# Seven steps change places in a merged list of two streams, and the second pass runs without GpSimd

### Which function is being tuned?

```python
# layer 0: two dense layers, each with a batch norm over all 8192 rows
h = relu(batchnorm((A_hat @ x) @ W1.T + b1))      # 256 -> 512
out = batchnorm(h @ W2.T + b2)                    # 512 -> 256
# layer 1: Chebyshev convolution, attention with 4 heads under a mask, MLP, three layer norms
# layer 2: two graph convolutions, then four LSTMs over windows of 1, 2, 3 and 4 nodes
for p in (1, 2, 3, 4):
    last = lstm_last(Wih[p-1], Whh[p-1], bih[p-1], bhh[p-1], windows(h, p))
    h = h.at[:, last_node_of_each_window(p), :].set(last)
# layer 3: graph attention with a softmax over neighbours
```

### What does the change do?

In the second pass ScalarE applies the batch norm's scale and shift to the first quarter of a tile, VectorE to the other three; ScalarE then casts to fp16 with Relu, and VectorE takes the maximum with zero in the subtraction. GpSimd has no copy left. The affine part of a tile is issued ahead of the casts of the tile before. In the third pass seven steps take other places in the list.

```diff
 ORDER = """
-gcn1 norm_y mix1 turn_y inp0 cell0 norm_l0 hid0 inp1 cell1 cheb hid1 conv norm_g1 inp2 cell2 hid2 inp3 turn_x1
-cell3 hid3 pack3 q x1_bias k inp4 cell4 hid4 v scores exps inp5 cell5 hid5 turn_probs inp6 cell6 hid6 pack4 attend inp7
-cell7 hid7 inp8 cell8 hid8 inp9 attn_out cell9 hid9 inp10 norm_g2 cell10 hid10 turn_x2 turn_state norm_l2
-x2_bias mlp_up gelu_split xa_bias turn_xc mlp_down norm_g3 gat norm_l1 gat_exps turn_xb turn_att gcn0 gat_mix
-mix0 norm_l3
+norm_y gcn1 mix1 turn_y inp0 cell0 hid0 norm_l0 inp1 cell1 cheb hid1 conv inp2 cell2 norm_g1 hid2 inp3 turn_x1 cell3
+hid3 pack3 q x1_bias k inp4 cell4 hid4 v scores exps inp5 cell5 hid5 turn_probs inp6 cell6 hid6 pack4 attend inp7
+cell7 hid7 attn_out inp8 cell8 hid8 norm_g2 inp9 cell9 hid9 inp10 turn_x2 cell10 hid10 turn_state norm_l2 x2_bias
+mlp_up gelu_split turn_xc xa_bias mlp_down norm_g3 gat norm_l1 gat_exps turn_xb turn_att gcn0 gat_mix mix0 norm_l3
 """.split()
...
             @block.scalar
-                def relu(s, r, i):
+                def affine(s, r, i):
                     act.wait_ge(h_in[i][s], r * 16 + 16)
+                    nc.scalar.activation(hid[i][s][:, 0, :], hid[i][s][:, 0, :], ACT.Identity, bias=bn1[:, 1, 0:1],
+                                         scale=bn1[:, 0, 0:1]).then_inc(aff_act[s], 1)
+
+                def high(s, r, i):
+                    act.wait_ge(o_ps[s], r * 2 + i + 1)
                     for m in range(HT):
-                        nc.scalar.activation(hid[i][s][:, m, :], hid[i][s][:, m, :], ACT.Relu, bias=bn1[:, 1, m:m + 1],
-                                             scale=bn1[:, 0, m:m + 1]).then_inc(rel[s], 1)
+                        if m == 0:
+                            act.wait_ge(aff_act[s], r * 2 + i + 1)
+                        else:
+                            act.wait_ge(aff_dve[s], (r * 2 + i) * (HT - 1) + m)
+                        nc.scalar.activation(hl[s][m // KT][:, 0, m % KT, :], hid[i][s][:, m, :], ACT.Relu)\
+                            .then_inc(rel_hi[s], 1)
...
                 with act.Fori(0, ROUNDS // 2 - 1) as r:
-                    for s in range(STREAMS):
-                        relu(s, r, 1)
-                        out_bias(s, r * 2 + 1)
-                    for s in range(STREAMS):
-                        relu(s, r + 1, 0)
-                        out_bias(s, r * 2 + 2)
+                    affine(1, r, 1)
+                    high(0, r, 1)
+                    out_bias(0, r * 2 + 1)
+                    affine(0, r + 1, 0)
+                    high(1, r, 1)
+                    out_bias(1, r * 2 + 1)
+                    affine(1, r + 1, 0)
+                    high(0, r + 1, 0)
+                    out_bias(0, r * 2 + 2)
+                    affine(0, r + 1, 1)
+                    high(1, r + 1, 0)
+                    out_bias(1, r * 2 + 2)
...
             @block.gpsimd
-                def high(s, n, i):
-                    pool.wait_ge(o_ps[s], n)
-                    for m in range(HT):
-                        pool.wait_ge(rel[s], n * HT - (HT - 1 - m))
-                        nc.gpsimd.tensor_tensor(hl[s][m // KT][:, 0, m % KT, :], hid[i][s][:, m, :],
-                                                zero[:, 0:1].broadcast_to([P, TILE]), ALU.add).then_inc(rel_hi[s], 1)
...
             @block.vector
-                def low(s, n, i):
+                def affine(s, r, i):
+                    dve.wait_ge(h_in[i][s], r * 16 + 16)
+                    for m in range(1, HT):
+                        nc.vector.tensor_scalar(hid[i][s][:, m, :], hid[i][s][:, m, :], bn1[:, 0, m:m + 1],
+                                                bn1[:, 1, m:m + 1], ALU.mult, ALU.add).then_inc(aff_dve[s], 1)
+
+                def low(s, r, i):
                     for m in range(HT):
-                        dve.wait_ge(rel_hi[s], n * HT - (HT - 1 - m))
-                        nc.vector.tensor_tensor(hl[s][m // KT][:, 1, m % KT, :], hid[i][s][:, m, :],
-                                                hl[s][m // KT][:, 0, m % KT, :], ALU.subtract).then_inc(rel_lo[s], 1)
+                        dve.wait_ge(rel_hi[s], (r * 2 + i) * HT + m + 1)
+                        nc.vector.scalar_tensor_tensor(hl[s][m // KT][:, 1, m % KT, :], hid[i][s][:, m, :], 0.0,
+                                                       hl[s][m // KT][:, 0, m % KT, :], ALU.max, ALU.subtract)\
+                            .then_inc(rel_lo[s], 1)
...
```

More of the change, by code:

```diff
@@ L79 @@
 FIRST_HALF = """
-norm_y turn_y norm_l0 cheb conv norm_g1 turn_x1 q x1_bias k v scores exps turn_probs attend attn_out norm_g2
-turn_x2 x2_bias mlp_up gelu_split xa_bias mlp_down norm_g3 norm_l1 turn_xb gcn0 mix0
+norm_y turn_y norm_l0 cheb conv norm_g1 turn_x1 q x1_bias k v scores exps turn_probs attend attn_out norm_g2 turn_x2
+x2_bias mlp_up gelu_split xa_bias mlp_down norm_g3 norm_l1 turn_xb gcn0 mix0
 """.split()
 ORDER = """
-gcn1 norm_y mix1 turn_y inp0 cell0 norm_l0 hid0 inp1 cell1 cheb hid1 conv norm_g1 inp2 cell2 hid2 inp3 turn_x1
-cell3 hid3 pack3 q x1_bias k inp4 cell4 hid4 v scores exps inp5 cell5 hid5 turn_probs inp6 cell6 hid6 pack4 attend inp7
-cell7 hid7 inp8 cell8 hid8 inp9 attn_out cell9 hid9 inp10 norm_g2 cell10 hid10 turn_x2 turn_state norm_l2
-x2_bias mlp_up gelu_split xa_bias turn_xc mlp_down norm_g3 gat norm_l1 gat_exps turn_xb turn_att gcn0 gat_mix
-mix0 norm_l3
+norm_y gcn1 mix1 turn_y inp0 cell0 hid0 norm_l0 inp1 cell1 cheb hid1 conv inp2 cell2 norm_g1 hid2 inp3 turn_x1 cell3
+hid3 pack3 q x1_bias k inp4 cell4 hid4 v scores exps inp5 cell5 hid5 turn_probs inp6 cell6 hid6 pack4 attend inp7
+cell7 hid7 attn_out inp8 cell8 hid8 norm_g2 inp9 cell9 hid9 inp10 turn_x2 cell10 hid10 turn_state norm_l2 x2_bias
+mlp_up gelu_split turn_xc xa_bias mlp_down norm_g3 gat norm_l1 gat_exps turn_xb turn_att gcn0 gat_mix mix0 norm_l3
 """.split()
@@ L637, in psems @@
                 return [pctx.enter_context(nc.semaphore(f"{name}_{s}")) for s in range(STREAMS)]
-            rel, rel_hi, rel_lo, o_ps, o_out, o_stats, o_stored = (
-                psems(n) for n in ("rel", "rel_hi", "rel_lo", "o_ps", "o_out", "o_stats", "o_stored"))
+            aff_act, aff_dve, rel_hi, rel_lo, o_ps, o_out, o_stats, o_stored = (
+                psems(n) for n in ("aff_act", "aff_dve", "rel_hi", "rel_lo", "o_ps", "o_out", "o_stats", "o_stored"))
             hid = [first_hid, [pool_mem[s][:, 0:HT * TILE].rearrange("p (m n) -> p m n", m=HT) for s in range(STREAMS)]]
@@ L694, in _ @@
                     nc.scalar.activation(small[:, 40 + s:41 + s], ident[:, 0:1], ACT.Copy).then_inc(o_out[s], 1)
-                for s in range(STREAMS):
-                    relu(s, 0, 0)
-                with act.Fori(0, ROUNDS // 2 - 1) as r:
-                    for s in range(STREAMS):
-                        relu(s, r, 1)
-                        out_bias(s, r * 2 + 1)
-                    for s in range(STREAMS):
-                        relu(s, r + 1, 0)
-                        out_bias(s, r * 2 + 2)
-                for s in range(STREAMS):
-                    relu(s, ROUNDS // 2 - 1, 1)
+                affine(0, 0, 0)
+                affine(1, 0, 0)
+                high(0, 0, 0)
+                affine(0, 0, 1)
+                high(1, 0, 0)
+                with act.Fori(0, ROUNDS // 2 - 1) as r:
+                    affine(1, r, 1)
[10 more added lines that the diff above has]
+                    out_bias(1, r * 2 + 2)
+                affine(1, ROUNDS // 2 - 1, 1)
+                for s in range(STREAMS):
+                    high(s, ROUNDS // 2 - 1, 1)
                     out_bias(s, ROUNDS - 1)
@@ L746, in out_stat @@
                     st.then_inc(o_stats[s], 1)
-                for s in range(STREAMS):
[L750 to L759, removed]
+                affine(0, 0, 0)
+                affine(1, 0, 0)
+                low(0, 0, 0)
+                affine(0, 0, 1)
+                low(1, 0, 0)
+                with dve.Fori(0, ROUNDS // 2 - 1) as r:
+                    affine(1, r, 1)
+                    low(0, r, 1)
+                    out_stat(0, r * 2)
+                    affine(0, r + 1, 0)
+                    low(1, r, 1)
+                    out_stat(1, r * 2)
+                    affine(1, r + 1, 0)
+                    low(0, r + 1, 0)
+                    out_stat(0, r * 2 + 1)
+                    affine(0, r + 1, 1)
+                    low(1, r + 1, 0)
+                    out_stat(1, r * 2 + 1)
+                affine(1, ROUNDS // 2 - 1, 1)
+                for s in range(STREAMS):
+                    low(s, ROUNDS // 2 - 1, 1)
                     out_stat(s, ROUNDS - 2)
```

### What did one profiled run look like?

How to read it: one execution, slowest core, us unless ns; L and a number is a source line. 1 busy time by engine, 2 the same in 40 slices (tenths; PEclk the granted TensorE clock), 3 DMA queues, 4 the chain that set the end, 5 groups by cost and what they waited for, 6 DMA issues and landing times.

```text
span 2532.4 us, 54063 instructions
## 1 busy us (share of the span) xinstructions
PE 2138.2 (84%) x20579; PEld 1722.8 (68%) x20579; DVE 1705.4 (67%) x4498; ACT 1284.4 (51%) x3083; POOL 394.3 (16%) x302
## 2 busy tenths in 40 slices
PE   8979569798988889797979798888979797979786
PEld 5633358686777768685868677776868586867675
DVE  6779456767676676757676767667675767676743
ACT  4656235464545546464645454554636454645443
POOL 0049111111111110111111111111111111111100
PEclk9989779898999999998989899999999899989997
DMA  7866100000000000000000000000000000000000
GB/s 262 280 231 234 42 9 2 18 10 2 27 2 26 2 27 2 26 2 27 2 6 22 1 28 2 26 2 27 2 26 2 27 2 20 8 2 10 1 9 9
DMA packets 37894, 92.54 MB, mean 37 GB/s; under 512 B 2544, under 2 KB 27120, under 8 KB 33392
## 3 DMA queue, kind: packets, MB, share of 16 engines
q1 hardware_dynamic: 37616, 88.86, 10.4%
HBM read 55.29 MB, written 33.55 MB: 35 GB/s over the span
## 4 chain that ended last, share of the span: by engine, by line
PE 50%; DVE 24%; ACT 8%; issue 7%; POOL 0%; DVEq 0%; DMA 0%; ACTq 0%; POOLq 0%
PE ps L249 15%; PE ps L251 14%; PE ps L250 14%; DVE t L1445 3%; DVE stats L1411 3%; DVE pool_mem L1594 3%; DVE t L1454 2%; ACT hl_a L1216 1%; ACT pool_mem L1269 1%; PE ps L962 1%; PE ps L992 1%; DVE x L1436 1%; ACT hl_a L1276 1%; PE ps L1086 1%; PE ps L1039 1%
## 5 line engine op out<-in xcount | busy, mean ns | idle before, releaser
L1261 ACT ACTIVATE pool_mem<-ps,lstm_b 128x128 f32<-128x128 f32 (+2 forms) x1248 | 434.4, 410 | 412.9 <-PE ps L251 387.1
L249 PE MATMUL ps<-hl_a,w_hi 128*128 128x256 f16 (+2 forms) x1984 | 469.4, 259 | 58.1 <-DVE hl_a L1605 28.4
L250 PE MATMUL ps<-hl_a,w_hi 128*128 128x256 f16 (+2 forms) x1984 | 468.4, 259 | 0.0
L251 PE MATMUL ps<-hl_a,w_lo 128*128 128x256 f16 (+2 forms) x1984 | 468.4, 259 | 0.0
L1348 POOL TENSOR_TENSOR rstd<-ve,nhalf 128x4 f32<-128x4 f32 x112 | 119.9, 1070 | 1538.6 <-DVE ve L1430 1538.6
L249 PE MATMUL ps<-pool_mem,w_hi 128*128 128x128 f16 (+2 forms) x1536 | 313.2, 234 | 22.1 <-DVE pool_mem L1599 21.9
L251 PE MATMUL ps<-pool_mem,w_lo 128*128 128x128 f16 (+2 forms) x1536 | 312.8, 234 | 0.0
L250 PE MATMUL ps<-pool_mem,w_hi 128*128 128x128 f16 (+2 forms) x1536 | 312.8, 234 | 0.0
L249 PE MATMUL ps<-hl_b,w_hi 128*128 128x168 f16 (+1 forms) x1024 | 277.8, 283 | 5.0 <-DVE hl_b L1605 3.8
L250 PE MATMUL ps<-hl_b,w_hi 128*128 128x168 f16 (+1 forms) x1024 | 277.5, 283 | 0.0
L251 PE MATMUL ps<-hl_b,w_lo 128*128 128x168 f16 (+1 forms) x1024 | 276.5, 282 | 0.0
(11 more groups left out here) (219 smaller groups left out, 4954.9 us busy)
## 6 DMA issues: line engine op xcount, KB each, us to landing
xa<-in_x SPq DMA_DIRECT2D x32, 512.0 KB, 5.8
h_scratch<-pool_mem SPq DMA_DIRECT2D x16, 1024.0 KB, 4.3
pool_mem<-h_scratch SPq DMA_DIRECT2D x16, 1024.0 KB, 6.3
pool_mem<-in_wpack SPq DMA_DIRECT2D x16, 704.0 KB, 4.1
o_scratch<-act_in SPq DMA_DIRECT2D x16, 512.0 KB, 5.8
act_in<-o_scratch SPq DMA_DIRECT2D x16, 512.0 KB, 5.4
out<-xb SPq DMA_DIRECT2D x16, 512.0 KB, 3.5
row<-in_rows SPq DMA_DIRECT2D x1, 1408.0 KB, 10.2
```

The lines of the kernel that those rows point to most:

```text
L249: nc.tensor.matmul(o, l[0], r[0], start=first, stop=False, skip_group_check=True)
L250: nc.tensor.matmul(o, l[0], r[1], start=False, stop=False, skip_group_check=True)
L251: return nc.tensor.matmul(o, l[1], r[0], start=False, stop=last, skip_group_check=True)
L1261: op = nc.scalar.activation(gates[s][:, g, m * w:(m + 1) * w], ps[s][:, g, m * w:(m + 1) * w], ACT.Tanh, bias=lstm_b[:, bias:bias + 1], sc ...
```

### How fast was the old version?

| What | Value |
|---|---|
| time, median | 2532.68 us |
| profiled execution, its span | 2534.21 us, 2532.4 us |
| busy in the span: TensorE, VectorE, ScalarE, GpSimd | 84%, 67%, 51%, 16% |
| busy from 200 to 220 us (second pass): TensorE, VectorE, ScalarE, GpSimd | 18.68, 20.00, 13.69, 18.22 us |
| two tiles of one stream, second pass: starts of VectorE's first subtraction | 186.00 and 198.07 us |
| load of a hidden tile of 1 MB, issue to landing, median | 6.3 us |
| half a round of the third pass, by norm_l2 on VectorE | 1012.96 to 1148.24 us |

### Faster or slower?

The edit cost 0.89% of the run time.

After the change the kernel takes 2555.3 us (median of four runs, 2549.97 to 2556.17) against 2532.77 before: a ratio of 1.0089, 95% interval 1.0071 to 1.0107. It is slower by 22.5 us. The profiled execution took 2554.56 us, its span is 2552.8 us. The second pass became faster, the third lost more than that.

The account below looks back on a forecast made before the run. It took VectorE to bound the second pass: 8 us won there less 2 for the longer start, 6 us less, then 3 us more in the third pass, from 2532.77 to likeliest 2529.5 us, range 2512 to 2547.

Parts of the forecast that it names:

- 6 us less: Second pass: about 0.5 us a tile won without GpSimd's copies, 8 us in all, less 2 for the longer start.
- 3 us more: Third pass: moved steps of the list cost 0.2 us in each of 15 half rounds, either sign possible.
- +0.2 us a half round for the moved steps: Third pass: steps move between spans where TensorE is mostly fed; 3 us more over 15 half rounds, either sign possible.
- norm_g2's move a gain of under 1 us: Third pass: norm_g2 no longer precedes the last cell's sum, 3.3 us, of which under 1 was in the way.
- norm_y and turn_xc without effect: Third pass: both pass only steps that use none of their engines, so no effect.
- the 5.5 forecast: Second pass, VectorE's time a tile: seven steps at 0.67 us, two statistics at 0.68, some 5.5 us with overlap.
- The brake: Second pass: the affine step, moved up one round, waits sooner for the load of 6.3 us; no cost given.
- The way to slower: Delayed recurrent steps cost 15 us, loads eat half the second pass's gain: 2545 us; slower by over 0.2%: 0.28.

### Why was the prediction wrong?

It forecast 2529.5 us, slightly faster (its terms, 6 us less and 3 us more, give 2529.7); the kernel takes 2555.3. Two terms decide, and the larger had the wrong size by a factor of twelve. The parts below are differences of ratios, each ratio taken against the kernel before on the same chip.

**Main cause.** In the third pass norm_g1, the layer norm that makes x1, was moved on VectorE from ahead of cell2's sum to between that sum and hid2, the new hidden state of cell2. Moved alone it made the kernel 24 us slower (2539.1 us, ratio 1.0036, against 2516.3, 0.9943, both with the new second pass); put back in the changed kernel it gave 28 us (2523.6 us, 0.9979 against 1.0089). The way it acts: VectorE works in order, so it first stands idle for 0.98 us until cell2's gates are there, x1 comes later, and hid2, which waits behind norm_g1, collides with x1_bias, the bias that GpSimd adds to x1. One cast takes 2.45 us there instead of 0.43. Counted from the reciprocal root that GpSimd takes for norm_g1, hid2's result comes 0.9 us later: 0.3 from the waits (0.98 us for the gates against 0.70 for the tanh before) and 0.6 from the collision (2.45 - 0.43 us against 2.10 - 0.68), and TensorE waits for just that result: 2.3 us at cell3 instead of 1.4. In the 15 half rounds (runs through the list) the longer wait is 14 us. The rest is in part clock: in 5 of 15 half rounds the granted clock falls to 0.50 behind that wait and the stretch takes 1.66 us more, 8 us in all. Of about 6 us more, some 4 lie in the stretch from x2_bias to the root of norm_g3, the MLP: 16.24 us on the mean against 15.96 with norm_g1 put back, at a granted clock of 0.82 against 0.86. How norm_g1's place reaches there is not shown. That the harm is this wait, and not that x1 itself is late, is shown by the run in which x1_bias alone waits, until VectorE has made the low half of the turned x1, which comes behind hid2: with the changed list that kernel takes 2515.2 us, TensorE's wait is 0.3 us and the clock stays at 1.00 there. So it also takes away 1.1 of the 1.4 us that TensorE waited before the change.

**The step that failed: +0.2 us a half round for the moved steps, +3 us in all, with the note that norm_g1 now stands between cell2 and hid2.** The list costs 37 us (ratio 0.9943, 2516.3 us, with the old list and the new second pass; 1.0089, 2555.3 us, with the new one), 2.5 us a half round. The prediction saw the place but took it for a shift between spans in which TensorE is mostly fed. TensorE had a wait of 1.4 us on hid2 in the trace before, so a later hid2 lengthens that wait by as much (0.9 us each); and neither the collision with GpSimd nor the clock was in the sum.

**norm_l0 behind hid0.** Its effect was taken into the same 0.2 us. Put back alone it gave 12 us (2538.7 us, a ratio of 1.0041), of which 0.55 us a half round, 8 us, are seen: the Chebyshev step waits for it. In one half round its matmuls start 0.2 us later behind those ahead of them than with norm_l0 put back, and take 2.25 us instead of 1.95.

**attn_out, norm_g2 and turn_x2 earlier.** The prediction thought turn_x2 ahead of cell10 a loss and norm_g2's move a gain of under 1 us. Together the three gain: with them put back the kernel took 2563.1 us, 10 us more. Each undone alone in the changed kernel, the parts make 28 + 12 - 10 = 30 us of the 37; the other 7 are within what the intervals leave open, some 4 us on each part, and that the parts simply add up is not shown.

**norm_y and turn_xc without effect.** This follows from the program: norm_y is work of ScalarE and the gcn1 that it passes of TensorE and VectorE; turn_xc has no part on GpSimd, and the xa_bias that it passes has none elsewhere. So with these two alone moved each engine's order is the same as before; no run moved them alone.

**The second pass, 6 us gained.** The mechanism was right, that VectorE's subtraction is faster without GpSimd's copy beside it; the size was off: it gains 14 us (2516.3 us with the old list, a ratio of 0.9943), of which 9.8 us show as an earlier end of the pass in the changed kernel. The mis-sized term is the affine step (scale and shift) on VectorE, put at 0.67 us like the subtraction: three of them take 1.46 us end to end, and a further one adds 0.46 us. The subtraction itself takes 0.69 us, close to the 0.67 forecast. So a tile costs VectorE about 5.0 us (185.81 to 190.79 us) instead of the 5.5 forecast, and TensorE's 24 matmuls become the limit. The brake, the affine step's wait for a load, is there: 11.1 us of waiting on ScalarE from 165 to 245 us. It cost nothing from 180 to 220 us, where TensorE had work all the time.

**The way to slower** was named: delayed recurrent steps at 1 us a half round, with half of the second pass's gain lost to the loads, 2545 us. The delayed steps were the right path at less than half its size (2.5 us a half round for the whole list); the gain of the second pass was not halved, it was 14 us.

### What carries over to other kernels?

On an engine that works in order and serves two streams, a long step put ahead of a short one delays whatever waits for the short one: look first which wait of the busiest engine the short step releases, and by how much that engine already waits there. Before steps of VectorE are moved, see which GpSimd instruction runs beside them in the new place; holding that one, x1_bias, back until VectorE was idle was worth 36 us here, about as much as the whole loss from the list. A larger collision of this kind was left alone in both kernels: norm_l2 beside x2_bias (rows in the next section), for which TensorE waits up to 3.8 us a half round. Whether another place for x2_bias would pay was not tried. A wait of TensorE can cost more than its length when the granted clock falls behind it, so read the clock of the stretch beside the wait.

### What did the runs show of the hardware?

Some of VectorE's instructions beside a GpSimd tensor_tensor are not slowed in proportion: they end soon after GpSimd's does. The cast that began at 1074.98 us ended at 1077.43, 0.28 us behind the end of x1_bias (1077.15); before the change the multiply-add that began at 1077.59 ended at 1079.69, 0.55 us behind it (1079.14). The Trainium skill says of this, in "SBUF — State Buffer", section "SBUF: two separate sides", that GpSimd and a VectorE instruction in a two-port mode, or with two SBUF inputs while GpSimd's reads SBUF, take one shared port pair for a whole instruction: whichever starts first gets it, and the other one fully blocks. The trace agrees for the multiply-add of two SBUF inputs (2.10 us against 0.68), and for the cast of one (2.45 against 0.43) if that runs in a two-port mode, which the trace does not show.

The same happens to norm_l2, whose four steps run beside x2_bias and xa_bias, in the kernel after (before it is alike, 5.57 us and a wait of 4.02):

```profile
1146.99 2.35 POOL L1389 TENSOR_TENSOR xb<-x,row 128x1024 f32<-128x1024 f32 x1
1149.50 2.34 POOL L1395 TENSOR_TENSOR x<-xa,row 128x1024 f32<-128x1024 f32 x1 [0.16 <-POOL xb L1389]
1147.06 5.57 DVE L1461 TENSOR_SCALAR x<-t,mv,rstd 128x256 f32<-128x256 f32 x4 [1.12 <-POOL rstd L1373]
1152.04 2.19 PE L1017 MATMUL ps<-ident,x 128*128 128x128 f32 x8 [3.76 <-DVE x L1461]
```

Four such steps of norm_l0, with no GpSimd instruction beside them, take 1.38 us (from 1201.02). And not every instruction is held: a subtraction with one operand in PSUM (line 1506), which began at 281.70 us inside an x1_bias (280.36 to 282.71), took its usual 0.69 us.

The clock does not fall behind each wait: waits of 2.3 us ahead of cell3 were followed by a granted clock of 0.50 in 5 of 15 half rounds of the kernel after and in 3 of 15 with norm_g1 moved alone, and waits of 1.4 us in none of the 15 of the kernel before. What decides between them is not shown. The Trainium skill, in "TensorE: Matmul & The Clock Gate", section "What's actually happening", says that "the default state is throttled, and activity releases the throttle"; the trace agrees in that the clock is at 0.50 behind an idle stretch, in some half rounds, and returns to 1.00 while TensorE works.
